# A transformer decoder layer: self-attention's products per head land in the layout of the output projection, and loads for later stages move into the first steps

## The edit

The products with v and with the ones are made for each head alone: 64 columns of one sequence and one head go to the head's 32 partitions and the sequence's 64 columns, so that the result lies as the output projection wants it, and the way through DRAM goes. SyncE zeroes the k scratch ahead of the rest of x, and issues the 15 loads for later stages in steps 0, 1 and 2, five in each. TensorE begins when the q and k weights and the identity are there, and waits for the other constants later; VectorE normalises the first tokens before it splits the weights.

```diff
-    recip, att = f32("sa_recip", HG * SEQ), f32("sa_att", 2, HG, SEQ)
-    attT = f32("sa_attT", 2, TOK)
+    recip, att = f32("sa_recip", TOK), f32("sa_att", 2, TOK)
...
-    LOADS, LATER = 7, 15
+    LOADS, LATER = 6, 15
...
-            for dst, src in ((wq_raw[:, :], w["sa_wq"]), (wk_raw[:, :], w["sa_wk"])):
+            for dst, src in ((wq_raw[:, :], w["sa_wq"]), (wk_raw[:, :], w["sa_wk"]), (ident[:, :], w["ident"])):
                 sp.dma_start(dst, src).then_inc(s_qk, 16)
...
-            rest = slice(TPS * X_PARTS[-1], TILES)
-            sp.dma_start(x_sb[:, rest, :], x_dram[:, rest, :]).then_inc(x_loaded[-1], 16)
-            for dst, src in ((wqT[:, :, :], w["ca_wqT"]), (wkT[:, :, :], w["ca_wkT"]), (wv_raw[:, :], w["ca_wv"]),
...
-                sp.dma_start(dst, src).then_inc(s_later, 16)
-
             sp.wait_ge(s_zero, 4)
             sp.dma_start(k_dram.rearrange("x r a b g k -> (r a) x (b g k)"), zeros[0:MAX_ROW, :].unsqueeze(1).broadcast_to([MAX_ROW, 2, G1 * TOK]))\
               .then_inc(s_kzero, 16)
+            rest = slice(TPS * X_PARTS[-1], TILES)
+            sp.dma_start(x_sb[:, rest, :], x_dram[:, rest, :]).then_inc(x_loaded[-1], 16)
             sp.wait_ge(s_kzero, 16)
...
-                if live(s - 1, STEPS):
-                    wait(sp, s_att, s)
-
-                    for b in range(STEP):
-                        sp.dma_start(by_batch[1 - par][:, :, b, :], att[32 * b:32 * b + 32, 1 - par, :, :])\
-                          .then_inc(s_out[1 - par], 16)
-                    wait(sp, s_out[1 - par], STEP * moved(s - 1, 1 - par))
-                    sp.dma_start(attT[:, 1 - par, :], by_head[1 - par]).then_inc(s_move[1 - par], 16)
-
-            pipeline(sp, -2, STEPS + 1, body)
+                if isinstance(s, int) and 0 <= s < 3:
+                    for dst, src in of_later[5 * s:5 * s + 5]:
+                        sp.dma_start(dst, src).then_inc(s_later, 16)
+
+            pipeline(sp, -2, STEPS, body, 2, 4)
...
-                    if isinstance(s, int) and s == -3 and b == 1:
+                    if isinstance(s, int) and s == -3 and b == 2:
                         split_weights()
...
-            pe.wait_ge(s_wload, 16 * LOADS)
+            pe.wait_ge(s_qk, 48)
...
+                if isinstance(s, int) and s == -1 and b == 1:
+                    pe.wait_ge(s_wload, 16 * LOADS)
...
                     for out in (0, 256):
-                        for gp in range(2):
-                            for m in range(STEP):
-                                weights = v_bd[:, owner, m, :] if out == 0 else ones
-                                ins = nc.tensor.matmul(ps_pv[owner][32 * m:32 * m + 32, out:out + 256],
-                                                       weights[:, 32 * gp:32 * gp + 32], probs[:, owner, m, gp, :],
-                                                       start=(gp == 0), stop=(gp == 1), tile_position=(0, 32 * m),
-                                                       skip_group_check=True)
+                        for m in range(STEP):
+                            cols = slice(out + SEQ * m, out + SEQ * m + SEQ)
+                            weights = v_bd[:, owner, m, :] if out == 0 else ones
+                            for gp in range(2):
+                                for h in range(HG):
+                                    ins = nc.tensor.matmul(ps_pv[owner][32 * h:32 * h + 32, cols], weights[:, 32 * gp:32 * gp + 32],
+                                                           probs[:, owner, m, gp, SEQ * h:SEQ * h + SEQ],
+                                                           start=(gp == 0), stop=(gp == 1), tile_position=(0, 32 * h),
+                                                           skip_group_check=True)
                     ins.then_inc(s_PV, 1)
...
-                    wait(pe, s_move[par], moved(s - 2, par))
+                    wait(pe, s_att, s - 1)
+                    wait(pe, s_vbd, cap(2 * (s + 2), 2 * STEPS))
...
-                        ins = nc.tensor.matmul(ps_t[:, t * P:(t + 1) * P], attT[:, par, t * P:(t + 1) * P], wo[:, :],
+                        ins = nc.tensor.matmul(ps_t[:, t * P:(t + 1) * P], att[:, par, t * P:(t + 1) * P], wo[:, :],
                                                start=True, stop=True)
```

More of the change, by code:

```diff
@@ L152, in self_attention @@
     s_rec, s_att = sem("sa_reciprocal"), sem("sa_normalised")
[L153 to L161, removed]
     q_dram = nc.dram_tensor("sa_q_scratch", (2, 32, 3, STEP, HG, SEQ), FP32).ap()
@@ L187, in _ @@
         def _(sp):
-            for dst, src in ((wq_raw[:, :], w["sa_wq"]), (wk_raw[:, :], w["sa_wk"])):
+            for dst, src in ((wq_raw[:, :], w["sa_wq"]), (wk_raw[:, :], w["sa_wk"]), (ident[:, :], w["ident"])):
                 sp.dma_start(dst, src).then_inc(s_qk, 16)
[L190 to L193, removed]
+            for dst, src in ((q_rows[MAX_ROW:P, :], w["sa_q_rows"][MAX_ROW:P, :]),
+                             (k_rows[MAX_ROW:P, :], w["sa_k_rows"][MAX_ROW:P, :]), (z[:, :, :, :], w["sa_z"]),
+                             (wv[:, :], w["sa_wv"]), (ones_gd[:, :, :], w["sa_ones"]), (wo[:, :], w["sa_wo"])):
                 sp.dma_start(dst, src).then_inc(s_wload, 16)
-            rest = slice(TPS * X_PARTS[-1], TILES)
-            sp.dma_start(x_sb[:, rest, :], x_dram[:, rest, :]).then_inc(x_loaded[-1], 16)
-            for dst, src in ((wqT[:, :, :], w["ca_wqT"]), (wkT[:, :, :], w["ca_wkT"]), (wv_raw[:, :], w["ca_wv"]),
[L198 to L204, removed]
-                sp.dma_start(dst, src).then_inc(s_later, 16)
             sp.wait_ge(s_zero, 4)
@@ L209, in _ @@
               .then_inc(s_kzero, 16)
+            rest = slice(TPS * X_PARTS[-1], TILES)
+            sp.dma_start(x_sb[:, rest, :], x_dram[:, rest, :]).then_inc(x_loaded[-1], 16)
             sp.wait_ge(s_kzero, 16)
+            of_later = ((wqT[:, :, :], w["ca_wqT"]), (wkT[:, :, :], w["ca_wkT"]), (wv_raw[:, :], w["ca_wv"]),
+                        (mask_raw[:, :], w["ca_mask"]), (later.wo[:, :, :], w["ca_wo"]), (later.wg[:, :], w["ff_wg"]),
+                        (later.bg[:, :, :], w["ff_bg"]), (later.index[:, :], w["ff_index"]),
+                        (later.dest[:, :, :], w["ff_dest"]), (later.starts[:, :], w["ff_starts"]),
+                        (tri_raw[:, :], w["ff_tri"]), (later.thresholds[:, :, :], w["ff_thresholds"]),
+                        (later.upto[:, :, :], w["ff_upto"]), (later.run_no[:, :], w["ff_run_no"]),
+                        (later.pad[:, :, :], w["ff_pad"]))
             def body(s, par):
@@ L217, in body @@
                     wait(sp, s_written[1 - par], written(s + 1, 1 - par))
[L218 to L221, removed]
+                    sp.dma_start(q_st[0:MAX_ROW, 1 - par, :, :, :].rearrange("r b h q -> r (b h q)").bitcast(FP32),
+                                 q_dram[1 - par, :, :, :, :, :].rearrange("r a b h q -> (r a) (b h q)")).then_inc(s_placed[1 - par], 16)
+                    sp.dma_start(k_st[0:MAX_ROW, 1 - par, :, :, :].rearrange("r b g k -> r (b g k)").bitcast(FP32),
+                                 k_dram[1 - par, :, :, :, :, :].rearrange("r a b g k -> (r a) (b g k)")).then_inc(s_placed[1 - par], 16)
                 if live(s + 2, STEPS):
@@ L226, in body @@
                         wait(sp, s_placed[par], placed(s, par))
[L227 to L233, removed]
-                if live(s - 1, STEPS):
-                    wait(sp, s_att, s)
-                    for b in range(STEP):
-                        sp.dma_start(by_batch[1 - par][:, :, b, :], att[32 * b:32 * b + 32, 1 - par, :, :])\
-                          .then_inc(s_out[1 - par], 16)
-                    wait(sp, s_out[1 - par], STEP * moved(s - 1, 1 - par))
-                    sp.dma_start(attT[:, 1 - par, :], by_head[1 - par]).then_inc(s_move[1 - par], 16)
-            pipeline(sp, -2, STEPS + 1, body)
+                    for h in range(HG):
+                        sp.dma_start(q_dram[par, :, :, :, h, :].rearrange("r a b q -> r (a b) q"),
+                                     q_parts[32 * h:32 * h + 32, par, :, :].rearrange("r a (b q) -> r (a b) q", b=STEP).bitcast(FP32))\
+                          .then_inc(s_written[par], 16)
+                    for g in range(G1):
+                        rows = slice(HD1 * g, HD1 * g + HD1)
+                        sp.dma_start(k_dram[par, rows, :, :, g, :].rearrange("r a b k -> r (a b) k"),
+                                     k_parts[rows, par, :, :].rearrange("r a (b k) -> r (a b) k", b=STEP).bitcast(FP32))\
+                          .then_inc(s_written[par], 16)
+                if isinstance(s, int) and 0 <= s < 3:
+                    for dst, src in of_later[5 * s:5 * s + 5]:
+                        sp.dma_start(dst, src).then_inc(s_later, 16)
+            pipeline(sp, -2, STEPS, body, 2, 4)
         @block.gpsimd
@@ L355, in split_weights @@
             def split_weights():
-                dve.wait_ge(s_qk, 32)
```

(3 more changed lines are left out.)

## The computation

```python
x = x + self_attn(_layernorm(x))      # 16 query heads, 4 key/value heads, head size 8, ALiBi
x = x + cross_attn(ctx, _layernorm(x), ctx)   # 16 heads of size 64, causal
x = x + moe(_layernorm(x))            # 8 experts, top 2

def self_attn(x, Wq, Wk, Wv, Wo):
    q = (x @ Wq).reshape(b, s, 16, 8).transpose(0, 2, 1, 3)
    k = jnp.repeat((x @ Wk).reshape(b, s, 4, 8).transpose(0, 2, 1, 3), 4, axis=1)
    v = jnp.repeat((x @ Wv).reshape(b, s, 4, 8).transpose(0, 2, 1, 3), 4, axis=1)
    attn = jnp.einsum('bhqd,bhkd->bhqk', q, k) * 8 ** (-0.5)
    attn = attn + slopes[None, :, None, None] * rel[None, None, :, :]
    attn = jax.nn.softmax(attn, axis=-1)
    out = jnp.einsum('bhqk,bhkd->bhqd', attn, v)
    return out.transpose(0, 2, 1, 3).reshape(b, s, 128) @ Wo
```

## Where the time went without the edit

| what | value |
|---|---|
| median of 3 runs | 803.67 us (802.56 to 807.14) |
| profiled execution: its time, its span | 805.75 us, 803.9 us |
| TensorE (PE) busy | 635.8 us (79%) |
| VectorE (DVE) busy | 533.4 us (66%) |
| ScalarE (ACT) busy | 429.5 us (53%) |
| GpSimd (POOL) busy | 258.3 us (32%) |
| mean granted clock of TensorE | 0.931 of full speed |

### Its profile

How to read it: one execution, slowest core, us unless ns; L and a number is a source line. 1 busy time by engine, 2 the same in 40 slices (tenths; PEclk the granted TensorE clock), 3 DMA queues, 4 the chain that set the end, 5 groups by cost and what they waited for, 6 DMA issues and landing times. The chain is left out here.

```text
span 803.9 us, 24509 instructions
## 1 busy us (share of the span) xinstructions
PE 635.8 (79%) x8579; PEld 553.6 (69%) x8579; DVE 533.4 (66%) x1613; ACT 429.5 (53%) x958; POOL 258.3 (32%) x354
## 2 busy tenths in 40 slices
PE   2187877767749999999999999999751499999930
PEld 1165555545438888888988888888650499999930
DVE  3256656765455777888888889887754367777715
ACT  2155545544326666666666666666420377777720
POOL 2212221221021112333333333332234056767640
PEclk9999999999759999999999999999995699999975
DMA  8656456655124000000000000000004222222109
GB/s 261 171 132 147 106 140 151 150 147 130 31 79 198 9 9 16 19 20 20 20 21 20 20 20 20 14 14 12 12 22 86 48 73 75 74 73 70 52 8 313
DMA packets 81482, 60.36 MB, mean 75 GB/s; under 512 B 47552, under 2 KB 73793, under 8 KB 81168
## 3 DMA queue, kind: packets, MB, share of 16 engines
q1 hardware_dynamic: 70752, 48.10, 22.8%
q0 software_dynamic: 4544, 8.47, 3.4%
q10 hardware_dynamic: 6128, 3.02, 1.4%
HBM read 37.06 MB, written 23.41 MB: 75 GB/s over the span
## 5 line engine op out<-in xcount | busy, mean ns | idle before, releaser
L1168 POOL DMA_INDIRECT results_by_token<-ex_y,ex_dest x78 | 79.1, 1014 | 27.3 <-issue 25.2
L403 DVE TENSOR_REDUCE sa_z<-sa_ps_s 128x8 f32<-128x512 f32 x64 | 44.3, 691 | 62.4 <-PE sa_ps_s L494 60.3
L1279 PE MATMUL ex_o<-ex_w_now,ex_hT 128*128 128x128 f32 x624 | 75.7, 275 | 0.0
L1279 PEld LDWEIGHTS ex_o<-ex_w_now,ex_hT 128*128 128x128 f32 x624 | 72.8, 192 | 0.0
L827 DVE TENSOR_REDUCE ca_neg_max<-ca_st 128x8 f32<-128x512 f32 x64 | 43.3, 676 | 43.8 <-PE ca_st L1043 25.6
L712 POOL DMA_INDIRECT rows_by_expert<-ro_rows,ro_place_u x64 | 63.3, 989 | 22.4 <-issue 21.7
L1081 PE MATMUL ca_m<-ca_wo,ca_oT 128*128 128x128 f32 x512 | 63.8, 279 | 2.1 <-DVE ro_logits L915 2.1
L1192 ACT ACTIVATE ex_hT<-ex_h,ex_b_now 128x256 f32<-128x256 f32 x156 | 61.4, 473 | 4.0 <-PE ex_h L1268 3.5
L1268 PE MATMUL ex_h<-ex_xT_hi,ex_w_now 128*128 128x256 f32 x312 | 62.1, 297 | 1.3 <-DVE ex_xT_lo L1240 1.3
L756 ACT COPY ca_q<-ca_p 128x512 f32<-128x512 f32 x64 | 37.6, 588 | 47.6 <-PE ca_p L982 47.5
L1081 PEld LDWEIGHTS ca_m<-ca_wo,ca_oT 128*128 128x128 f32 x512 | 61.1, 195 | 2.4 <-issue 2.4
(11 more groups left out here) (198 smaller groups left out, 1812.8 us busy)
## 6 DMA issues: line engine op xcount, KB each, us to landing
sa_q_scratch<-sa_q_parts SPq DMA_DIRECT2D x64, 96.0 KB
sa_q_st<-sa_q_scratch SPq DMA_DIRECT2D x16, 384.0 KB, 3.8
sa_k_st<-sa_k_scratch SPq DMA_DIRECT2D x16, 384.0 KB, 4.6
ex_rows<-rows_by_expert SPq DMA_DIRECT2D x39, 130.0 KB, 2.3
w<-in_ff_w SPq DMA_DIRECT2D x2, 2048.0 KB, 10.1
co_both<-results_by_token SPq DMA_DIRECT2D x8, 512.0 KB, 7.8
ca_keys<-in_ctxT SPq DMA_DIRECT2D x16, 128.0 KB, 2.2
out_x<-x_sb ACTq DMA_DIRECT2D x8, 256.0 KB, 6.5
```

The source lines that it names most:

```text
L403: nc.vector.tensor_reduce(z[:, b % 2, :, MAX_ROW:MAX_ROW + G1], ps_s[b % 2][:, :].rearrange("p (a g k) -> p a g k", a=2, g=G1), axis=AX.X, ...
L1168: nc.gpsimd.indirect_dma_start(result_dram, at, y[:, q, h, :], None, bounds_check=TOPK * BATCH * SEQ - 1, oob_is_err=False)\
L1279: ins = nc.tensor.matmul(ps_o[q][:, h * P:(h + 1) * P], hT[:, q, c, h * P:(h + 1) * P], w2_now[:, (slot - 1) % SLOTS, c, :], start=(c == 0 ...
```

## A guess before measuring

The prediction took self-attention to be bound by TensorE's own serial work plus short waits. Its terms: 803.7 - 11 - 14 + 10 = 788.7, leaned lower to 787 us, range 776 to 801 in 8 of 10 cases.

## Timing with the edit

Faster: a run takes 2.9% less time than it did.

| | before | after |
|---|---|---|
| median | 803.12 us (802.42 to 807.14) | 781.92 us (779.74 to 782.24) |
| ratio, 95% interval | 1 | 0.9707 [0.9671, 0.9743] |
| profiled execution: time, span | 805.75, 803.9 us | 779.74, 777.9 us |
| TensorE busy, mean granted clock | 635.8 us, 0.931 | 626.5 us, 0.937 |

The kernel is faster by 21.2 us in the medians. A median counts every execution, while a ratio is made from the fast ones alone and is not the quotient of the medians: here the one gives 21.2 us and the other 0.0293 of 803, 23.5 us.

The account below looks back on a forecast made before the run.

Parts of the forecast that it names:

- The steps: Self-attention steps: attention's way through DRAM leaves SyncE's queue, placement issued about 2 us earlier; -14 of 15.9 us of waits.
- The products: Products with v and ones: 128 records of 64 columns instead of 32 of 256, +0.6 us a step, +10 us.
- way to a slower time: Products with v and ones: full-height weights don't overlap, 41 ns a record, +50 us, 829 us in all; slower 0.07.
- The start: Start of self-attention: k scratch zeroed ahead of later stages' loads, TensorE no longer waiting for all constants, -11 us.
- The tail: End of self-attention: the last output product is hidden behind the conversion of weights, 0.
- a lean: Products: weight loads of 32 columns may be cheaper than those of 64, so 787 us rather than 788.7.

Follow-up runs that it names:

- the start alone: Kernel before with the new order of the loads and the earlier release of TensorE, products and way through DRAM as before: 800.53 us against 801.6, ratio 0.9996.

## Afterwards

### Why the prediction was right in sum and wrong in its terms

The forecast was 787 us (776 to 801), faster; 781.92 us were measured. The total came near because its errors offset each other in part, which is luck.

**Main cause of the gain: one wait in SyncE's queue.** In the kernel before, SyncE issued four writes of the attention result to DRAM, waited for them to land, issued the read, and only then placed q and k for the next step's scores (the transfers that bring both back from DRAM): in one step read closely, 5.9 us after the step's first scores. SyncE waited 19.3 us in all for these writes to land, and TensorE waited 15.9 us for the placement in eleven steps, and 2.5 us for the read. With the products per head, which need no way through DRAM, and nothing else of the change, the kernel took 783.03 us, 0.976 [0.9737, 0.9781] of before, and first to last scores went from 172.3 to 152.6 us. With all transfers kept and only that wait and the read put behind the placement it took 0.981 [0.9751, 0.9871]: about 15 of the 19 us (10 to 20 by the interval) come from the place of the wait, and not from fewer bytes. The Trainium skill, "DMA: Bandwidth & Descriptors", section "Anatomy of one DMA — SWDGE (gpsimd) path", says that DMA engines don't wait on semaphores: any such wait happens on the issuing sequencer before dispatch. The traces agree for SyncE's queue: in the kernel before, with its wait ahead, the placement is issued at 130.81 us of a step begun at 124.93; with the wait moved behind it, at 130.58 of one begun at 127.63.

**The steps: -14 us forecast, about -19 measured, the products' price already paid.** The mechanism was right and the size too small. The forecast had the placement issued 2 us earlier; with the products per head alone it was issued, in a step read closely, 2.4 us after the step's first scores instead of 5.9, and all eleven waits were gone. Not in the term were the waits for the read (2.5 us) and the clock: in the kernel before, the steps that followed placement waits of 1.86, 2.78, 1.44 and 2.70 us have a granted clock of 0.83 to 0.85, while those that followed waits of 0.84 to 1.00 us have 1.00. The waits are not the whole of it, since the step from 58.09 to 68.88 us has 0.86 and followed no placement wait. Four stretches of the kernel before (engine busy times, then the clock):

```profile
103.90:114.48 10.58, 9.25 (x85) 6.52 (x85) 6.52 (x16) 5.27 (x13) 2.78 (x3) 0.84 0.61 145
114.48:124.93 10.45, 7.93 (x86) 5.79 (x85) 8.05 (x19) 6.46 (x15) 2.78 (x3) 1.00 0.58 143
124.93:135.87 10.94, 7.87 (x85) 5.87 (x85) 7.38 (x17) 5.86 (x14) 2.78 (x3) 1.00 0.58 141
135.87:146.65 10.78, 9.29 (x84) 7.07 (x85) 6.84 (x16) 5.32 (x14) 2.78 (x3) 0.84 0.65 149
```

The first and the last begin behind waits of 2.78 and 1.44 us, and TensorE is busy for 9.25 and 9.29 us with the work that takes 7.93 and 7.87 us in the others. With the products per head alone the mean clock of the stretch rose from 0.93 to 0.97. How much of the gain is clock was not isolated.

**The products: +10 us forecast, between 1.4 and 5.6 measured.** This is the step that failed. The forecast took the price of the finer products from a block of 32 small matmul records in cross-attention, 0.69 us, divided by 32 and multiplied by 128. But 0.69 us holds the run of one record to its end once (218 ns, the median of its records) and only 31 starts behind it: (0.69 - 0.22) / 31 = 15 ns from start to start, which gives 0.22 + 63 x 0.015 = 1.17 us for a product of 64 records. The trace has 1.10. With the products split in four and all else as before, the kernel took 1.0044 [1.0018, 1.007] of before, 3.5 us more. The products themselves make 1 us of it (0.06 us a step). The rest is of a kind that the forecast didn't have: in or ahead of the v projection, right behind the finer products, TensorE stood still three times, 2.7 us in all, for nothing that the profile names. The kernel before has no such wait, and the changed kernel has four (one of them inside the products), of 0.68 to 1.46 us, 3.6 in all. The forecast's way to a slower time, 41 ns for a record as in the v projection, failed by the same division: from start to start that projection takes (0.66 - 0.22) / 15 = 29 ns, and the products 14.

**The start: -11 us forecast, between 0 and -4 measured.** The first scores came 10.7 us earlier, as said. (The row that the forecast read for q's first parts, complete at 16.3 us, is that of k's; q's were complete at 15.97, which changes nothing.) The forecast mis-sized what the 15 loads do in their new place: the first four big ones and the mask, 2.3 MB, are issued between 38.24 and 41.77 us, right ahead of the placement for step 2, which then takes 8.7 us to land where the kernel otherwise shows 4.8; TensorE waits 4.74 us for it, and step 1 lasts 15.29 us. The prediction named these loads, and took 2 us off the steps for them. With the start alone the kernel took 0.9996 [0.9959, 1.0033] of before: no gain is left that the measurement can tell from none. The steps gave part of it back in longer placement waits (22.7 us instead of 15.9), and first to last scores took 4.7 us more than before; the traces don't account for all of the 10.7 us. On top of the new layout it took the ratio from 0.976 to 0.971, 4 us (1 to 8 by the intervals), but the medians only from 783.03 to 781.92; the two were measured at different times, and these runs can't say which is nearer. With the loads issued behind the last placement instead, the changed kernel took 773.39 us, 0.9645 [0.9616, 0.9674], so the loads in the first steps cost 5 us by the ratios (1 to 9), 7 by the traces and 8.5 by the medians, where 2 were forecast. The Trainium skill, "DMA: Bandwidth & Descriptors", section "Queues, rings and completion order", says that each engine consumes its descriptors in ring order; that agrees with a placement that lands late behind 2.3 MB issued on the same queue.

**The tail: 0 forecast, about -1.6 in the traces.** From the last scores to VectorE's first instruction of cross-attention it was 18.8 us before and 17.3 after. The last residual still stands behind the conversion of weights on VectorE, as forecast; what gave the difference ahead of it was not isolated.

In sum, forecast: -11 - 14 + 10, and 2 more as a lean, -17. By the ratios: -19 for the layout with its products, where -4 was forecast, and -4 for the start with its loads, where -11 was forecast, -23 in all. The layout gave 15 us more than forecast and the start 7 less.

### What to carry to other kernels

A wait for a landing in an issuing queue is charged to whatever stands behind it: look for the transfer that the bottleneck engine waits for, and read in the queue's own timeline what stands ahead of it; moving one wait and its read behind the placement gave most of what the whole new layout gave, and moving the writes there too cost 30 us. A load that is moved off the start has to go where no placement stands behind it, or the start's gain is paid back. And the price of many small matmuls is read from start to start, not from a block's busy time divided by its count; then look in the waits for `issue` lines that the coarser matmuls don't have.

### What the runs showed of the hardware that was not expected

- Matmuls of 64 columns on 128x32 tiles, with a weight load for each, ran as fast by the column as those of 256: 64 records in 117.67 - 116.76 = 0.91 us, 14.2 ns each, against 16 in 0.88 us. Weight loads (110 ns each) overlapped with the matmuls of the other column groups, all on the same rows:

```profile
116.75 0.94 PEld L510 LDWEIGHTS sa_ps_pv<-sa_probs,sa_v_bd 128*32 128x32 f32 x64 [0.54 <-issue]
116.76 1.10 PE L510 MATMUL sa_ps_pv<-sa_probs,sa_v_bd 128*32 128x64 f32 x64 [0.31 <-ACT sa_probs L292]
```

  The Trainium skill, "TensorE: Matmul & The Clock Gate", section "The mechanism", says in its list that weight loads overlap with matmuls in flight only when the row group differs; the text above that list also lets a load for the background weight buffer be pulled ahead. By the list alone the loads here wouldn't overlap, and the measurement decides: the tiles differ in their columns alone, and 64 loads and 64 matmuls ran within the same 1.1 us.
- The clock also fell without a placement wait ahead of it: in the kernel with the products per head alone, the step from 57.65 to 68.06 us has a granted clock of 0.85, and in the changed kernel those from 82.26 to 94.01 and from 94.01 to 104.58 us have 0.82 and 0.88, where the eight steps behind them have 1.00. What brings it down there isn't shown by these runs.
- A step can be long at full clock. With the products per head alone, the step from 87.97 to 99.13 us took 11.16 us at a granted clock of 1.00, where its neighbours take 9.4 to 9.5; TensorE stood still for 1.23 us in the middle of the v projection:

```profile
93.97 0.42 PE L521 MATMUL sa_ps_t<-sa_wv,sa_xT 128*64 128x32 f32 x8 [1.23 <-issue]
```

  All four kernels with the finer products have such waits, 2.7 to 3.9 us in all, in the early steps (0.2 to 1.7 us each) and once near the end (0.7 to 1.2), and none from the middle steps, in which the program's loop runs the same code again. These kernels also moved more on the queue that the profile calls `instruction`: 0.70 MB in 43 packets against 0.57 in 35. That TensorE waits there for code that is loaded for the first time fits both, but no run isolated it.
